# A routed mixture-of-experts on one core: rows gathered and scattered tile by tile through an inverse placement, results kept in plain rows

**Profiler page.** How to read it: one execution, slowest core, us unless ns; L and a number is a source line. 1 busy time by engine, 2 the same in 40 slices (tenths; PEclk the granted TensorE clock), 3 DMA queues, 4 the chain that set the end, 5 groups by cost and what they waited for, 6 DMA issues and landing times. The chain is left out here.

```text
span 2503.7 us, 54131 instructions
## 1 busy us (share of the span) xinstructions
PE 1802.5 (72%) x17852; PEld 1289.2 (51%) x17853; DVE 1556.4 (62%) x2850; ACT 1099.7 (44%) x2152; POOL 520.9 (21%) x462
## 2 busy tenths in 40 slices
PE   5994888755879999993089599989874320599930
PEld 2773555644769999993045234434343320477730
DVE  3653766574555566554478699989837962355555
ACT  2652555453544444441055177777763422233310
POOL 0442000024800000004646200000001337100046
PEclk8996999955679999997589599999997555799975
DMA  4334553024721111114323422322100125222254
GB/s 135 114 110 140 159 152 117 16 85 152 242 75 46 50 46 50 46 46 141 111 93 138 133 70 70 104 70 70 49 16 30 34 85 195 94 80 84 82 170 134
DMA packets 194208, 240.08 MB, mean 96 GB/s; under 512 B 24884, under 2 KB 153556, under 8 KB 193540
## 3 DMA queue, kind: packets, MB, share of 16 engines
q1 hardware_dynamic: 176152, 183.92, 23.5%
q0 software_dynamic: 17696, 54.02, 6.3%
q10 hardware_dynamic: 204, 0.05, 0.0%
HBM read 133.10 MB, written 103.84 MB: 95 GB/s over the span
## 5 line engine op out<-in xcount | busy, mean ns | idle before, releaser
L827 DVE TENSOR_REDUCE a_mx<-a_pmx 128x4 f32<-128x512 f32 (+1 forms) x448 | 457.6, 1057 | 88.1 <-PE a_pmx L778 68.0
L875 ACT ACTIVATE a_probs<-a_pst 128x512 f32<-128x512 f32 (+2 forms) x832 | 421.9, 562 | 202.3 <-PE a_pst L794 167.2
L1797 PE MATMUL m_ph<-m_zh,m_w 128*128 128x256 f16 x2808 | 322.0, 274 | 18.7 <-DVE m_zh L1875 18.5
L1811 PE MATMUL m_py<-m_w,m_zh 128*128 x2808 | 319.4, 273 | 0.1
L1797 PEld LDWEIGHTS m_ph<-m_zh,m_w 128*128 x2808 | 272.3, 98 | 60.1 <-issue 26.1
L1934 POOL DMA_INDIRECT m_got<-m_ys_d,m_slot x128 | 127.1, 993 | 771.9 <-issue 767.9
L1811 PEld LDWEIGHTS m_py<-m_w,m_zh 128*128 128x128 f16 x2808 | 268.3, 98 | 35.6 <-issue 2.0
L807 PE MATMUL a_pacc<-a_probs,a_V 128*32 128x256 f32 (+4 forms) x3456 | 246.8, 368 | 0.7 <-ACT a_probs L875 0.3
L1881 DVE CAST m_zh<-x_res 128x512 f16<-128x512 f32 x234 | 99.6, 426 | 207.1 <-ACT x_res L1847 103.6
L1845 ACT ACTIVATE x_res<-m_ph,m_b,m_s 128x256 f32<-128x256 f32 x312 | 157.2, 561 | 126.3 <-PE m_ph L1797 117.1
L766 PE MATMUL a_pmx<-a_Ks,a_Qs 48*128 48x192 f16 (+4 forms) x1280 | 166.7, 309 | 51.4 <-DMA a_V<-v_d 35.5
(11 more groups left out here) (207 smaller groups left out, 2959.7 us busy)
## 6 DMA issues: line engine op xcount, KB each, us to landing
xs_d<-a_zero POOLq DMA_DIRECT2D x26, 768.0 KB, 4.8
m_zh<-xs_d SPq DMA_DIRECT2D x78, 256.0 KB, 2.7
m_ys_d<-x_res SPq DMA_DIRECT2D x78, 256.0 KB, 2.2
v_d<-p_vt SPq DMA_DIRECT2D x16, 1024.0 KB, 4.6
parts_d<-p_part SPq DMA_DIRECT2D x64, 256.0 KB, 2.6
a_V<-v_d SPq DMA_DIRECT2D x32, 512.0 KB, 3.9
a_Qs<-parts_d SPq DMA_DIRECT2D x192, 64.0 KB, 2.7
a_Ks<-parts_d SPq DMA_DIRECT2D x192, 64.0 KB, 2.4
```

The costliest lines, as they stand in the source:

```text
L827: nc.vector.tensor_reduce(mx[:, part, :, ps[0]:ps[0] + len(ps), i], src, AX.X, ALU.max).then_inc(m_done, 1)
L875: nc.scalar.activation(probs[:, (hg * NV + g) % NGB, 2 * a + u % 2, 0:w], pst[:, bank(hg, u), 0:w], ACT.Exp, scale=HD ** -0.5).then_inc(ex ...
L1797: mm = nc.tensor.matmul(ph[:, (G * par + g) % 4, q * ROWS:(q + 1) * ROWS], self.w1[:, bass.ds(e, 1), c, wp, m * P:(m + 1) * P].rearrange(" ...
L1811: mm = nc.tensor.matmul(py[:, a, 0:D], hh[:, par, m, hp, a * P:(a + 1) * P], self.w2[:, bass.ds(e, 1), m, wp, :].rearrange("p a n -> p (a ...
```

**Timings so far.**

| | us |
|---|---|
| three runs: median (lowest to highest) | 2505.49 (2499.48 to 2506.9) |
| the profiled execution: its time | 2505.8 |
| the profiled execution: its span | 2503.7 |
| route, layer 0 and layer 1 | 18.7 and 22.7 |
| weights, layer 0 and layer 1 | 122.2 and 94.4 |
| tiles, layer 0 and layer 1 | 438.3 and 258.7 |
| combine, layer 0 and layer 1 | 90.2 and 97.3 |

**Task.**

```
gates = softmax(z @ gate.T + b)             # z: normed, modulated token rows
_, top_idx = top_k(gates, 2)
for i in range(8):
    mask = any(top_idx == i)
    out += mask * (act(z @ W1[i].T + b1[i]) @ W2[i].T + b2[i])
x = x + gate_row * out                      # layer 1: the two results weighted first
```

**Change tried.**

**z in token order.** `moe_input` keeps only two chunks of `zh` in SBUF and SP stores each to `z_d` in DRAM in token order (8 transfers of 512 KB a layer). The save of `x` there goes away; SBUF has room for the scratch of the later blocks, and only layer 0 saves 8 of the 32 tiles (1 MB, at the start of `moe_weights`, and waits for it) and loads them back in `moe_combine`. The zeros during the attention and the 64 scatters of `moe_weights` go away.

**An inverse placement.** `moe_route` now also computes, for each of the 9984 rows of the expert array, which token to take (`take`) and where its result goes (`give`). A row number is split into its place within 128 and its column of 78; DVE writes one-hot matrices of both in bf16 (`colh`, 128 x 1248, and `rowh`, 128 x 2048, in four chunks), ACT and POOL multiply `colh` by the token's number (`colv`), PE adds up 64 products of 128 rows by 156 columns, and DVE turns the sums into indices with ten small operations.

**Tile by tile.** In `moe_tiles` POOL gathers the rows of a tile from `z_d` (two indirect transfers) and scatters its results to `y_d` (two more), so that the two results of every token stand in plain rows, the first choices in one half and the second in the other.

**Combine from plain rows.** SP loads `y_d` with plain transfers of 512 KB, four tiles at a time and three buffers deep; the additions are done on four tiles at once by POOL and DVE (layer 0) or by ACT, DVE and POOL (layer 1).

The diff, cut to its core:

```
-        self.zero_out, self.sent, self.got_in = keep("zero_out"), [keep("sent0"), keep("sent1")], [keep(f"got_in{i}") for i in range(4)]
+        self.got_x, self.sent_y = ([keep(f"{n}{i}") for i in range(2)] for n in ("got_x", "sent_y"))
...
-        self.x_d = nc.dram_tensor("x_d", (N_TOK, D), F32, kind="Internal").ap()
-
-        self.xs_d = [nc.dram_tensor(f"xs_d{i}", (XT * ROWS, 2 * D), F16, kind="Internal").ap() for i in range(2)]
+        self.x_d = nc.dram_tensor("x_d", (EXPERTS * P, D), F32, kind="Internal").ap()
+
+        self.z_d = [nc.dram_tensor(f"z_d{i}", (N_TOK, 2 * D), F16, kind="Internal").ap() for i in range(2)]
...
-                    for j in range(XT * ROWS // (A * P)):
-
-                        pool.wait_ge(pv_done, NX * (j + 1))
-                        dst = self.xs_d[layer][j * A * P:(j + 1) * A * P, :].rearrange("(a p) n -> p a n", p=P)
-                        pool.dma_start(dst, zero[:, :].unsqueeze(1).broadcast_to([P, A, 2 * D])).then_inc(self.zero_out, 16)
...
-                    for t in range(TILES):
-                        for k in range(2):
-                            pool.indirect_dma_start(self.xs_d[layer][:, :], bass.IndirectOffsetOnAxis(ap=self.slot[:, k, t:t + 1], axis=0),
-                                                    self.zh[:, t, :, :].rearrange("p a d -> p (a d)"), None).then_inc(sent[k], 16)
-                    for k in range(2):
-                        pool.wait_ge(sent[k], 16 * TILES * (layer + 1))
...
+                    if normed:
+                        sp.dma_start(self.x_d.rearrange("(t p) d -> p t d", p=P), self.x[:, 0:EXPERTS, :]).then_inc(x_out, 16)
+                        sp.wait_ge(x_out, 16)
...
-                        sp.dma_start(self.x_d.rearrange("(t p) d -> p t d", p=P)[:, bass.ds(TPB * b, TPB), :], self.x[:, bass.ds(TPB * b, TPB), :]).then_inc(x_out, 16)
-                    sp.wait_ge(x_out, 16 * B)
+
+                    def slot(b, k):
+                        if u := at(b, k, FINAL):
+                            n, h, _ = u
+                            sp.wait_ge(lo_done, n + 1)
+                            sp.dma_start(self.z_d[layer].rearrange("(t p) n -> p t n", p=P)[:, bass.ds(HT * n, HT), :],
+                                         zh[:, h, :, :, :].rearrange("p t w d -> p t (w d)")).then_inc(zh_out[h], 16)
+
+                    run(sp, slot)
+                    for h in range(2):
+                        sp.wait_ge(zh_out[h], 16 * B)
...
+                    for c in range(CH):
+                        pool.wait_ge(col_set, c + 1)
+                        nc.gpsimd.tensor_tensor(colv[:, span(c), 1, :], colh[:, span(c), :], over_n(step_b, c, XC), ALU.mult).then_inc(val2, 1)
...
+                    for c in range(CH):
+                        act.wait_ge(col_set, c + 1)
+                        nc.scalar.activation(colv[:, span(c), 0, :], colh[:, span(c), :], ACT.Copy, scale=places[:, 0:1]).then_inc(val1, 1)
...
+                    for c in range(CH):
+                        pe.wait_ge(row_set, c + 1)
+                        pe.wait_ge(val1, c + 1)
+                        pe.wait_ge(val2, c + 1)
+                        for n in range(c * NC, (c + 1) * NC):
+                            mm = nc.tensor.matmul(pinv[:, 0:2 * XC], rowh[:, n, :], colv[:, n, :, :].rearrange("p w c -> p (w c)"), start=n == 0, stop=n == N2 - 1)
+                    mm.then_inc(inv_done, 1)
...
-                    link(nc.vector.tensor_copy(self.slot[:, :, :], fl[:, :, :]))
-
+                    link(nc.vector.tensor_copy(ints[:, 0, :], fl[:, :, :].rearrange("p k t -> p (k t)")))
+                    link(ts(ints[:, 1, :], ints[:, 0, :], P - 1, None, ALU.bitwise_and))
+                    link(ts(ints[:, 2, :], ints[:, 0, :], 7, None, ALU.arith_shift_right))
+                    for w in range(2):
+                        nc.vector.tensor_copy(rc[:, w, :], ints[:, 1 + w, :]).then_inc(rc_ready, 1)
+                    dve.wait_ge(rc_ready, 2)
+                    dve.wait_ge(cast, 2)
+                    for c in range(CH):
+                        tt(colh[:, span(c), :], over_i(NC, XC), over_n(rc[:, 1, :], c, XC), ALU.is_equal).then_inc(col_set, 1)
+                        tt(rowh[:, span(c), :], over_i(NC, P), over_n(rc[:, 0, :], c, P), ALU.is_equal).then_inc(row_set, 1)
                     E1 = EXPERTS - 1
...
+                    dve.wait_ge(inv_done, 1)
+                    link(nc.vector.tensor_copy(m[:, 0, :], pinv[:, 0:XC]))
+                    link(stt(out=m[:, 1, :], in0=pinv[:, XC:2 * XC], scalar=float(P), in1=m[:, 0, :], op0=ALU.mult, op1=ALU.add))
+                    link(ts(m[:, 2, :], m[:, 0, :], 0.0, None, ALU.is_equal))
+                    link(ts(m[:, 3, :], pinv[:, XC:2 * XC], float(TILES), -float(N_TOK), ALU.is_ge, ALU.mult))
+                    link(tt(m[:, 4, :], m[:, 2, :], places[:, 1 + N2:], ALU.mult))
+                    link(stt(out=m[:, 4, :], in0=m[:, 1, :], scalar=-1.0, in1=m[:, 4, :], op0=ALU.add, op1=ALU.add))
+                    link(nc.vector.tensor_copy(self.give[:, :], m[:, 4, :]))
+                    link(stt(out=m[:, 2, :], in0=m[:, 1, :], scalar=-1.0, in1=m[:, 2, :], op0=ALU.add, op1=ALU.add))
+                    link(tt(m[:, 2, :], m[:, 2, :], m[:, 3, :], ALU.add))
+                    link(nc.vector.tensor_copy(self.take[:, :], m[:, 2, :]))
...
+                    def get(j):
+                        for a in range(2):
+                            pool.indirect_dma_start(xr[:, j % 2, a, :], None, self.z_d[layer][:, :],
+                                                    bass.IndirectOffsetOnAxis(ap=self.take[:, 2 * j + a:2 * j + a + 1], axis=0)).then_inc(got_x[j % 2], 16)
+
+                    def put(j):
+                        for a in range(2):
+                            pool.wait_ge(y_taken, 2 * j + a + 3)
+                            pool.indirect_dma_start(self.y_d[:, :], bass.IndirectOffsetOnAxis(ap=self.give[:, 2 * j + a:2 * j + a + 1], axis=0),
+                                                    y[:, j % 2, a, :], None).then_inc(sent_y[j % 2], 16)
+
+                    get(0)
+                    get(1)
+                    for j in range(XT + 1):
+                        if j + 2 < XT:
+                            pool.wait_ge(tr_done, j + 1)
+                            get(j + 2)
+                        if j >= 1:
+                            put(j - 1)
...
-                        sp.wait_ge(y_taken, 2 * j + 4)
-                        sp.dma_start(self.ys_d[bass.ds(j * ROWS, ROWS), :].rearrange("(a p) n -> p a n", p=P), y[:, par, :, :]).then_inc(y_out[par], 16)
...
+            got = sb("got", [P, NG, 2, HT, D])
...
+                            for k in range(2):
+                                sp.dma_start(got[:, n % NG, k, :, :], rows[k, :, n * HT:(n + 1) * HT, :]).then_inc(got_in[n % NG], 16)
...
+                                g0 = got[:, n % NG, 0, t, :]
+                                nc.scalar.activation(g0, g0, ACT.Copy, scale=self.wt[:, 0, n * HT + t:n * HT + t + 1]).then_inc(first, 1)
...
-                        for k in range(2):
-                            pool.indirect_dma_start(got[:, t % NG, k, :], None, self.ys_d[:, :],
-                                                    bass.IndirectOffsetOnAxis(ap=self.slot[:, k, t:t + 1], axis=0)).then_inc(got_in[t % NG], 16)
...
+                            pool.wait_ge(got_in[n % NG], 32 * (n // NG) + 32)
+                            nc.gpsimd.tensor_tensor(g0, g0, g1, ALU.add).then_inc(mixed, 1)
+                        else:
+                            pool.wait_ge(gate_in, 16)
+                            pool.wait_ge(mixed, HT * (n + 1))
+                            nc.gpsimd.tensor_tensor(g0, g0, of_b(n), ALU.mult).then_inc(gated, 1)
...
-                            link(nc.vector.tensor_tensor(g0, g0, g1, ALU.add))
-                        else:
-                            link(nc.vector.tensor_scalar(g0, g0, self.wt[:, 0, t:t + 1], None, ALU.mult))
-                            link(nc.vector.scalar_tensor_tensor(out=g0, in0=g1, scalar=self.wt[:, 1, t:t + 1], in1=g0, op0=ALU.mult, op1=ALU.add))
-                        link(nc.vector.tensor_tensor(g0, g0, gate[:, t // TPB, :], ALU.mult))
-                        nc.vector.tensor_tensor(self.x[:, t, :], self.x[:, t, :], g0, ALU.add).then_inc(done, 1)
...
+                    def mix(n):
+                        for t in range(HT):
+                            dve.wait_ge(first, HT * n + t + 1)
+                            g0, g1 = got[:, n % NG, 0, t, :], got[:, n % NG, 1, t, :]
+                            nc.vector.scalar_tensor_tensor(out=g0, in0=g1, scalar=self.wt[:, 1, n * HT + t:n * HT + t + 1], in1=g0, op0=ALU.mult, op1=ALU.add).then_inc(mixed, 1)
+
+                    def gate_on(n):
+                        g0 = got[:, n % NG, 0, :, :]
+                        dve.wait_ge(mixed, n + 1)
```

(6 more changed lines are left out.)

207 lines of the change are left out of this document (107 added, 100 removed).

**Outcome.** New time over old: 0.9851, so faster.

| | median of the runs (lowest to highest) | ratio to before, 95% interval |
|---|---|---|
| before | 2505.53 us (2499.48 to 2506.9, four runs) | |
| changed | 2466.24 us (2462.16 to 2469.69, four runs) | 0.9851 (0.983 to 0.9873) |

The change wins 39.3 us, where 49 were forecast. The stages run from the end of one block's barrier to the next; the first block, 33.0 us in both kernels, isn't listed. Measured so, layer 0's route before is 19.0 us and not the 18.7 of the table ahead. The last row runs to the end of the span; to its own barrier it is 53.1 us in the changed kernel, the measure used for it in the experiments.

A forecast was written before the change was run, and what follows sets the result against it. POOL's transfers were taken to set the end of both combines and layer 1's weights, other things the remaining stages. Terms -41 + 1 - 44 - 43 + 60 + 17 + 1 = -49 from 2505.8 gave 2457 us, range 2425 to 2492.

The forecast's parts named there:

- Weights, layer 1: Layer 1's weights: without scatters the block ends with DVE, 37.1 us, and loads lose a rival, about 4; -41 us.
- Weights, layer 0: Layer 0's weights: the save of x with its wait +5, the scatters' absence -4; +1 us, bounds -3 to +7.
- Combine, layer 0: Layer 0's combine: POOL and DVE one after the other, 4.55 us a chunk, loads hidden; 46.2 against 90.2, -44 us.
- Combine, layer 1: Layer 1's combine: 5.45 us a chunk of DVE and POOL, eight take 43.6; 54.3 against 97.3, -43 us.
- Route: Both routes: the inverse placement's DVE and POOL work without overlap, +30 us a layer, +60; bounds 22 to 32 each.
- Tiles: Both layers' tiles: ends +11, starts +4, loop +2 us; transfers otherwise hidden under PE's products.
- Input: The input blocks: the last store of z is hidden; 0.5 us left a layer, +1.
- Attention: The attention blocks: 0 us, as PE and DVE set them and the zeros only wait there.
- POOL as the bound: Layer 1's tiles: POOL's issues set the tile; at 2.0 us an issue +62 us, 2519; chance 0.07.
- Casts that hold POOL's issues: Layer 1's tiles: each of four issues waits for a whole DVE cast, +16 us, 2473; chance 0.12.
- DVE and POOL overlap: Routes and combines: the engines run in parallel, -16, -13 and -16 us, 2412; chance 0.10.
- Late gathers: Layer 1's tiles: gathered rows come late and PE waits 1.2 us a tile, 2504; chance 0.03.

The follow-up runs named there:

- c0_add_first: Changed kernel with DVE's addition of chunk n-1 ahead of its gate product of chunk n in layer 0's combine; 2452.29 us, ratio 0.9792.
- c_ring4: Changed kernel with four instead of three chunk buffers in both combines, order as it was; 2454.52 us, ratio 0.9791.
- c_order_dve: Changed kernel with four buffers in both combines, layer 0's addition on DVE, layer 1's loads ahead of stores; 2444.23 us, ratio 0.9769.
- r_dense: Changed kernel with POOL's route product moved to DVE and tokens innermost in the one-hot arrays; 2460.77 us, ratio 0.9821.
- r_pairs: Changed kernel with POOL's route product moved to DVE and pairs of tokens innermost in the one-hot arrays; 2439.45 us, ratio 0.9736.
- a_zeros: Changed kernel with POOL's stores of zeros during the attention, and their wait, put back; 2468.09 us, ratio 0.9845.
- t_extra2: Changed kernel with two more gathers a tile by POOL in layer 1's tiles, into unread spare buffers; 2507.33 us, ratio 1.0016.

**Why the prediction was right, and where not.**

**Weights, layer 1: -41, measured -43.1.** The wait that was to go went, and the loads gained without a rival; but the gain was under-priced, and the result lies past the term's own bound of 41. DVE's last split ended 51.0 us after the stage's start (2085.3 to 2136.29) instead of 57.0 (2053.3 to 2110.26), 6.0 and not 4.

**Weights, layer 0: +1, measured +0.9**, by two terms that were both too large. The wait for the save was to cost 5: 4.44 us lie between its issue and the first load, but the first turn ends only 1.7 us later after the stage's start (23.25 to 639.81, against 21.5 to 615.22), and two kernels that took it away won 0 and 1.5. That the two errors cancel is luck. The scatters' absence was to give 4: eight turns' ends lie 94.8 us apart (639.81 to 734.61) instead of 95.6, 0.8.

**Combine, layer 0: -44, measured -32.5. The step that failed.** The prediction put it: "The loads, 1 MB a chunk, take 2.9 us at 358 GB/s and hide behind that." It priced the loads by their rate and left out when they may start. A buffer was given back behind an operation that waited for the next load, and then 5.5 us of issue and landing began. c0_add_first and c_ring4 remove only that and reach 46.8 and 46.9, the 46.2 of the forecast. The prediction had listed it among what would be wrong ("a combine set by its loads"); it had given it no chance of its own. The compute part was right: DVE's operation behind POOL's took 3.35 us, over the 3 forecast. The closeness of 46.8 to 46.2 is in part chance, for the first chunk came 10.8 us after the stage's start, against 9 (7.0 for 2.5 MB, which is 7.3 at the prediction's own 2.9 us a MB, and 2).

**Combine, layer 1: -43, measured -43.5**, and less exact than it looks. The first chunk came 7.8 us after the stage's start (6.8 forecast), eight chunks took 42.0 (43.6), and part of these were waits for loads behind SP's stores: without them a chunk is 4.8 us, and c_order_dve took 50.7 against 53.1. A compute part priced too high hid the same omission as in layer 0.

**Route: +60, measured +55.1** (27.9 and 27.2; the bounds were 22 to 32). One after the other was right, and it holds for bf16 operands. POOL's product was priced at 2.6 us and took 2.1, which over four chunks is 2.0 of the 2.1 and 2.8 us by which the routes came out cheaper. The Trainium skill (Vector Engine (DVE) Microarchitecture Reference, Performance modes) has the single pace where one operand's innermost step is 0, and the changed kernel agrees: 2.28 us for 2048 elements. The Trainium skill's other page (VectorE: DVE Perf Modes, The perf-mode tier table) gives bf16 twice the pace, and the trace agrees once no operand has that step: 1.22 us in r_dense and r_pairs.

**Tiles: +17, measured +18.7.** The ends cost 4.8 and 5.0 us instead of 5.6 each, as the drain was 3.98 and not 5.29; the starts 2.4 and 2.0, as forecast; the loop 0.3 in layer 0 and 4.3 in layer 1 (first product to DVE's last result, 252.8 against 248.5 us), inside its bounds of 0 to 6. The traces give 3.2 of the 4.3. DVE's casts take 455 ns instead of 426 on average, 2.3 us in 78, all of it in the 17 that start late in an issue of POOL; PE's waits for the copy behind them grew by as much, from 18.5 to 20.8 us. And the first 48 products take 7.26 us instead of 6.37, at a granted clock of 0.52 over their first 4 us instead of 0.75: PE had stood 1.51 us between its first transposes, for a gather. The last 1.1 us are open. That the casts are the cause is read from when they start; no run moves the issues away from them.

**Input: +1, measured +0.4. Attention: 0, measured +0.6**, which is -3.6 in layer 0 and +4.2 in layer 1. Of the -3.6 the attention itself has 2.9, the zeros' by a_zeros; the rest is in the output block. Of the +4.2 the attention has 3.3, and the stall above is the part that is found. Both sums are small because two parts of opposite sign cancel (input: -1.4 and +1.8), not because nothing moved.

**The rivals.** POOL as the bound: no, at 1.28 us an issue; t_extra2 confirms its price. Casts that hold POOL's issues: an issue took 990 and 973 ns beside them, 993 before. The Trainium skill (SBUF — State Buffer, SBUF: two separate sides) says that a DVE operation in a mode that takes both ports, as its copies in float32 do, keeps GpSimd from writing descriptors; nothing of it shows in these durations. What does show goes the other way: issues held casts, for 0.10 to 0.14 us each in 17 of 78, a price that the prediction didn't name (its term for DVE's losses to issues, 2 with bounds 0 to 6, covers it). DVE and POOL overlap: no (its price in the prediction for layer 1's combine, 16 us, is 18.8 by its own chunk of 3.1 instead of 5.45). Late gathers: no, after the first two tiles. The mechanism of the forecast was right except in layer 0's combine. Its sum was 10 us too good by the medians and 5.4 by the profiled executions; the combine's 11.5 us were made up in part by the routes (4.9) and layer 1's weights (2.1), which is luck. (The parts add up to -43.4, as the spans do; 0.2 lie around the span.)

**What to carry to other kernels.**

- A transfer that takes less time than the work beside it is hidden only if it may start early enough. For a ring of buffers write down which instruction frees a buffer, what stands ahead of it on its engine, and add issue and landing; then compare with the number of buffers. Here swapping two lines was worth 11 us, and so was a fourth buffer; but where a store stood ahead of the load in SP's queue, the fourth buffer was worth nothing.
- Work given to POOL beside DVE, with two operands from SBUF on both, wasn't parallel work here: moving it to DVE won in all three places where it was tried (2.8 us a route, 7.0 in layer 0's combine, 6.0 in layer 1's, 44.5 to 38.5).
- A block that ends with indirect transfers of POOL paid for a drain (1.9 to 5.3 us here); loads for the next block can be issued in it, which won 6.4 us.

**What the runs showed of the hardware.**

- DVE's bf16 operation with two operands took 2.28 us for 2048 elements with an innermost step of 0 and 1.22 with pairs; 1.45 and 0.80 for 1248.
- PE's products of 128 rows by 156 columns took 0.14 us each at a granted clock of 0.50 with weights and moving data at a step of 2 elements, the same as at 1, and 0.29 at a step of 16.
- DVE and POOL shut each other out in bf16 as in float32, where both read two operands from SBUF: a chunk of the route took 5.65 us, 1.4 + 2.2 of DVE and 2.1 of POOL.
- POOL's queue drained for 3.98 us after 156 indirect transfers (half gathers, half scatters), where it took 5.29 after 64 scatters, and for 1.86 at the end of layer 1's tiles in t_extra2, after 230. What sets it is open. Plain loads beside it weren't seen to be held (first use 5.9 us after the issue).
- DVE's casts of 512 elements took 0.53 to 0.57 us instead of 0.43 when they started 0.27 to 0.32 us before the end of an indirect transfer's issue on POOL: all 17 such casts in layer 1's tiles, and none of the other 61.
- After 2.95 us in which PE stood (1752.64 to 1755.59), its granted clock was 0.57 from 1757 to 1761, that is mostly 1.2 GHz, and 1.00 before and after.
